# A graph network on one core: the weighted one-hots of the second half written slot by slot, with the records in f32

## Chip, cores and metric

The kernel runs on one core of one Trainium2 chip. The metric is device time in microseconds (us), from three runs. Engine names are those of the profile: PE is TensorE (PEld its weight loads), DVE is VectorE, ACT is ScalarE, POOL is GpSimd, SP is SyncE.

## What is computed

Two message-passing layers over a graph of 3125 nodes and 53125 edges, all vectors 128 wide. Cut to what matters:

```python
# edges are sorted by dst; x is [3125, 128], edge_attr is [53125, 128]
agg0 = segment_sum(x[dst] * edge_weight[:, None], src)
x1   = layernorm(x + agg0 @ W0)
agg1 = segment_sum(edge_attr, dst)
h    = layer_norm(relu(concat([x1, agg1, u]) @ W1 + b1), g1, be1)
h    = layer_norm(relu(h @ W2 + b2), g2, be2)
out  = layernorm(x1 + h @ W3 + b3)
```

`agg0` gathers by dst and sums by src, the other way round than the edges are sorted. The kernel never gathers. It builds blocks of the weighted adjacency matrix from one-hot rows by matmul, and multiplies `x` by them.

## The kernel before

The nodes are cut into 25 tiles of 125 (`TILES`, `W`). Every engine has an instruction stream of its own, written out by hand, and semaphores tie the streams together; nothing is reordered by a scheduler.

**First half, `window_step` and `keep`, one step for each of 25 windows.** A window holds the 2304 edges that contain all the edges of one dst tile, as 128 partitions by 18. DVE gives every edge a rank within its bucket (the tile of its src), and PE sorts the edges by matmul into *records*: for each partition and each of 26 slots four fields, the source node within its tile, the target node within its tile, and the edge weight as two f16 parts. ACT copies each window's records from PSUM into the array `records` (L478 to L485, two ACTIVATE instructions; each value is written twice in a row, as an f16 pair) and then the sum of `edge_attr` into `agg1` (L487). ACT also makes 11 of the 18 one-hots of each window (L461, L466), DVE the other 7 (L715).

**Second half, `tile_steps`, one step for each of 25 tiles and four more to drain.** In step `b` PE builds the 25 adjacency blocks of tile `b` (`blocks`, L971: for each slot two f16 matmuls of a target one-hot with a weighted source one-hot, one for each weight part), ACT copies them to SBUF in groups of four (`keep_adj`, L513), and PE multiplies `x` by them (`aggregate`, L981, f32). Between these lie the four layer stages of earlier tiles, one of each: matmuls (L1020 to L1025), sums (L836, L840), statistics (L849, L855) on DVE, `std`, `normed` and the turned copies on ACT (L552, L565, L531, L534).

DVE works one tile ahead. In step `b` it makes, for tile `b + 1`, in this order: the source one-hots (`source_one_hot`, L742: all 26 slots by 128 nodes in one TENSOR_TENSOR compare, 3328 f16 elements per partition), the target one-hots (`target_one_hot`, L738, the same), the first weighted set (`weigh` with k = 0, L747: source one-hots times weight part), then the normalisation of the layers, then the second weighted set (`weigh` with k = 1), then `rstd` and `offset` (L861, L865). All operands of the four big instructions are f16 pairs, which is why `records` holds every value twice. `tgt1h` and `weighted` have two buffers each, `src1h` one. The first tile is made before the loop, once the last window's records are in (L759 to L776).

PE starts tile `b` when `tgt1h` and both parts of `weighted` are there (L963, L964). DVE may write a buffer for tile `b + 1` when PE has built the blocks of tile `b - 1` (L737, L746). Steps 4 to 23 run in a hardware loop of two steps a turn (L274), so there the addresses of `records` come from a register.

Of the kernel before, what the change touches and what calls it, by code (L numbers as in the profile page):

```python
# [21 lines left out]
F16 = mybir.dt.float16  # L22
BF16 = mybir.dt.bfloat16
ALU = mybir.AluOpType
ACT = mybir.ActivationFunctionType
AX = mybir.AxisListType

P = 128
# [5 lines left out]
TILES = N_NODES // W  # L34
# [5 lines left out]
B = TILES + 1  # L40
SLOTS = TILES + 1
PARTS = 2
W_SCALE = 4096.0
FIELDS = 2 + PARTS
# [3 lines left out]
PAIR = 2  # L48
# [15 lines left out]
def wait_count(engine, semaphore, count):  # L64

    if isinstance(count, int) and count <= 0:
        return
    engine.wait_ge(semaphore, count)
# [5 lines left out]
def gnn(nc, x, src, dst, edge_attr, edge_weight, w0, u, w1, b1, g1, be1, w2, b2, g2, be2, w3, b3, out):  # L74
    with ExitStack() as ctx:
        def sb(name, shape, dt=F32):
            return ctx.enter_context(nc.sbuf_tensor(name, shape, dt))
# [10 lines left out]
        node_no = sb("node_no", [P, P], F16)  # L88
# [55 lines left out]
        def carve(parts, shape, dt=F32):  # L144
            n = 1
            for k in shape:
                n *= k
            words = n if dt in (F32, I32) else -(-n // 2)
            at = taken[0]
            taken[0] += words  # L150
            assert taken[0] <= ARENA
            flat = arena[0:parts, at:at + words]
            flat = flat if dt == F32 else flat.bitcast(dt)[:, 0:n]
            if len(shape) == 2:
                return flat.rearrange("p (a b) -> p a b", b=shape[1])
            return flat
# [8 lines left out]
        assert (TILES - 1) % RING == 0  # L165
        taken[0] = J * D
        tgt1h, weighted = [None, None], [None, None]
        tgt1h[0], src1h = carve(P, [SLOTS, P], F16), carve(P, [SLOTS, P], F16)
        weighted[0] = [carve(P, [SLOTS, P], F16) for _ in range(PARTS)]
        assert taken[0] <= RING * J * D  # L170
        taken[0] = RING * J * D
# [2 lines left out]
        adj = [carve(W, [GROUP * W]) for _ in range(3)]  # L174
# [10 lines left out]
        in_set = [sb(f"in_set{i}", [P, B * J, 2], F16) for i in range(PAIR)]  # L185
        count = [sb(f"count{i}", [P, B, J], F16) for i in range(PAIR)]
        own_count = sb("own_count", [P, B, J], F16)
        records = sb("records", [P, TILES, FIELDS, SLOTS, 2], F16)
        agg1 = sb("agg1", [D, TILES, W])
        extra0 = sb("extra0", [P, TILES, D])  # L190
        x1_kept = extra0[0:W]
# [9 lines left out]
        agg1_own = sb("agg1_own", [D, W])  # L201
# [20 lines left out]
        names = """iota number rank_no ones before ident zeroed eps dst_in sampled below below_n start_sum start_f start bucket_end node_no  # L222
            x_in weights_in u_rep ones_bf row_mm row row_steps setup checked in_set count base own_count rank at_rank values at_node lo1_now distance at_node_act
            rec_mm agg1_mm records agg1 cover cover_sum flag_f flag
            tgt1h src1h weighted adj_mm adj agg_mm agg0 agg1_own
            layer_mm relu sums stats mean_var std rstd offset normed result turn_mm turned kept
            gen_turn gen_zeroed gen_in gen_x gen_dve gen_mm gen_step gen_own gen_own_mm gen_done step""".split()
        s = {n: sem(f"s_{n}") for n in names}
# [61 lines left out]
        sources, targets, weights = (win_src, src), (win_dst, dst), (win_w, edge_weight)  # L290
# [154 lines left out]
        def _(act):  # L445
# [28 lines left out]
            def keep_sums(g, p):  # L474
                act.wait_ge(s["rec_mm"], g + 1)
                by_bucket = rec_ps[p][:, 0:FIELDS * B].rearrange("p (b f) -> p b f", f=FIELDS)

                nc.scalar.activation(  # L478
                    records[:, 0:TILES, :, bass.ds(g, 1), :].rearrange("p t f a c -> p t f (a c)"),
                    by_bucket[:, 0:TILES, :].unsqueeze(3).to_broadcast([P, TILES, FIELDS, 2]), ACT.Copy) \  # L480
                    .then_inc(s["records"], 1)

                nc.scalar.activation(
                    records[:, bass.ds(g, 1), :, TILES:SLOTS, :].rearrange("p a f s c -> p (a f) (s c)"),
                    by_bucket[:, TILES:B, :].rearrange("p c f -> p f c").to_broadcast([P, FIELDS, 2]), ACT.Copy).then_inc(s["records"], 1)  # L485
                act.wait_ge(s["agg1_mm"], g + 1)
                nc.scalar.activation(cols(agg1, g), agg1_ps[p][:, 0:W], ACT.Copy).then_inc(s["agg1"], 1)  # L487

# [88 lines left out]
        def _(dve):  # L577
# [145 lines left out]

            edge_windows(dve, window_step)

            def from_records(b, k):

                one = records[:, bass.ds(b, 1), k, :, :].rearrange("p a s c -> p (a s) c")
                return one.unsqueeze(2).to_broadcast([P, SLOTS, P // 2, 2])

            def by_pairs(rows):
                return rows.rearrange("p s (n c) -> p s n c", c=2)
# [2 lines left out]

            def target_one_hot(b, p):
                wait_count(dve, s["adj_mm"], BATCHES * (b - 1))  # L737
                TT(by_pairs(tgt1h[p]), from_records(b, 1), every_node, ALU.is_equal).then_inc(s["tgt1h"], 1)  # L738

            def source_one_hot(b):  # L740
                wait_count(dve, s["weighted"], PARTS * b)
                TT(by_pairs(src1h), from_records(b, 0), every_node, ALU.is_equal).then_inc(s["src1h"], 1)  # L742

            def weigh(b, p, k):
                dve.wait_ge(s["src1h"], b + 1)
                wait_count(dve, s["adj_mm"], BATCHES * (b - 1))  # L746
                TT(by_pairs(weighted[p][k]), by_pairs(src1h), from_records(b, 2 + k), ALU.mult).then_inc(s["weighted"], 1)  # L747

            dve.wait_ge(s["checked"], 4 * len(PART_ENDS))
            nc.vector.tensor_reduce(cover[:, 0:1], covered[:], AX.X, ALU.add).then_inc(s["cover"], 1)
# [3 lines left out]
            TS(cover[:, 1:2], cover[:, 1:2], float(P), None, ALU.is_gt).then_inc(s["cover"], 1)  # L756


            dve.wait_ge(s["records"], 2 * TILES)  # L759
            dve.wait_ge(s["agg1_mm"], TILES - 1)  # L760
            dve.wait_ge(s["node_no"], 1)
            dve.wait_ge(s["zeroed"], 1)
            target_one_hot(0, 0)
            source_one_hot(0)
            weigh(0, 0, 0)
            dve.wait_ge(s["cover_sum"], 1)
            TS(flag_f[:, 0:1], flag_ps[0:1, 0:1], float(N_EDGES), None, ALU.not_equal).then_inc(s["flag_f"], 1)
# [13 lines left out]
            with dve.If(general > 0):  # L781
# [28 lines left out]
                with dve.Fori(0, TILES) as t:  # L810
# [2 lines left out]
                    own_x = x_sb[:, bass.ds(t, 1), :].rearrange("p a f -> p (a f)")  # L813
                    TT(own_x, own_x, gen0_ps[0:W, 0:D], ALU.add).then_inc(s["gen_own"], 1)
                    dve.wait_ge(s["gen_own"], 2 * t + 2)
                TT(by_pairs(tgt1h[0]), from_records(0, 1), every_node, ALU.is_equal).then_inc(s["gen_zeroed"], 1)
                for k in range(PARTS):
                    nc.vector.memset(weighted[0][k], 0.0).then_inc(s["gen_zeroed"], 1)
                dve.wait_ge(s["gen_zeroed"], 3 + PARTS)
# [2 lines left out]

            def tile(b, p, new, lo, hi):
                more = new and not (isinstance(b, int) and b == TILES - 1)
                if more:
                    source_one_hot(b + 1)
                if more:
                    target_one_hot(b + 1, 1 - p)
                    weigh(b + 1, 1 - p, 0)
# [55 lines left out]
        def _(pe):  # L885
# [17 lines left out]
            def window_step(g, k):  # L903
                p = k % PAIR
                new_part = isinstance(g, int) and g + 1 in PART_ENDS
                if not new_part:
                    count_ranks(g + 1, 1 - p)

                pe.wait_ge(s["at_rank"], g + 1)
                pe.wait_ge(s["values"], g + 1)  # L910
                wait_count(pe, s["records"], 2 * (g - PAIR + 1))
                for j in range(J):
                    i = MM(rec_ps[p][:, 0:FIELDS * B], at_rank[p][:, j // 2, :, j % 2], values[p][:, j, :],  # L913
                           start=(j == 0), stop=(j == J - 1))
                i.then_inc(s["rec_mm"], 1)

                pe.wait_ge(s["at_node"], g + 1)
                pe.wait_ge(s["at_node_act"], g + 1)
                pe.wait_ge(s_attr_in[k], 16 * (g // RING + 1) if isinstance(g, int) else 16 + 4 * (g - k))
                wait_count(pe, s["agg1"], g - PAIR + 1)  # L920
                for j in range(J):
                    i = MM(agg1_ps[p][:, 0:W], attr[k][:, j * D:(j + 1) * D], at_node[p][:, j, :],  # L922
                           start=(j == 0), stop=(j == J - 1))
                i.then_inc(s["agg1_mm"], 1)
                if new_part:
                    count_ranks(g + 1, 1 - p)
# [148 lines left out]
```

## Time and profile before

| | |
|---|---|
| median of 3 runs | 483.32 us (483.02 to 483.85) |
| the profiled execution | 484.41 us |
| its span, first to last instruction | 482.8 us |
| busy, PE / DVE / ACT / POOL | 87% / 86% / 67% / 12% |
| mean granted clock of TensorE | 0.951 |

The profiled execution took 484.41 us, of which 482.8 us is the span that the trace covers; 1.6 us lies around it. In a timeline row the first two numbers are the start and the time from the start of the first to the end of the last instruction of the row, in us; `xN` is how many instructions it merges, and a bracket tells how long the engine sat idle before it and what released it. The duration of a DVE or ACT instruction reaches past the start of the next one; the time from one start to the next, called the *pitch* below, is what an instruction costs its engine.

### The profile page before, as it was taken

What the parts mean: (1) busy time and instruction counts of PE and PEld (TensorE: products, weight loads), DVE (VectorE), ACT (ScalarE), POOL (GpSimd) and SP (SyncE); (2) the same over time, 40 slices, a digit from 0 to 9 for tenths busy, and PEclk for the clock granted to TensorE, in tenths of its full rate; (3) what the DMA queues carried; (4) which work ended last, traced back from release to release, by engine and by line L of the source; (5) the groups of instructions that cost most, each with busy time, mean ns of one, the idle gap of its engine ahead of it and who ended that gap; (6) DMA issues with size and microseconds to landing.
All of it is one profiled execution on the core that took longest, in us unless ns stands there. A gap on an engine that the chain in (4) does not pass through costs nothing.

```text
span 482.8 us, 12599 instructions
## 1 busy us (share of the span) xinstructions
PE 418.2 (87%) x4338; PEld 393.9 (82%) x4338; DVE 416.7 (86%) x657; ACT 321.2 (67%) x873; POOL 56.0 (12%) x77
## 2 busy tenths in 40 slices
PE   0639883989988888799999999999999999999943
PEld 0529782978878787699999999999999999999931
DVE  4599999999999999999988888988898898888133
ACT  2285838588888886255676667776667777666731
POOL 5444510000000000693000000000000000000000
PEclk9978995899999999899999999999999999999965
DMA  4466735755555520000000000000000000000000
GB/s 120 109 215 191 229 109 176 278 198 188 195 195 195 195 98 0 1 1 2 2 7 7 7 7 8 9 9 7 7 7 7 7 12 7 7 7 7 7 12 17
DMA packets 17725, 34.52 MB, mean 72 GB/s; under 512 B 6794, under 2 KB 14484, under 8 KB 14484
## 3 DMA queue, kind: packets, MB, share of 16 engines
q1 hardware_dynamic: 15940, 33.53, 20.5%
q0 software_dynamic: 1312, 0.38, 0.7%
q8 instruction: 30, 0.49, 0.4%
q10 hardware_dynamic: 432, 0.03, 0.1%
q14 instruction: 11, 0.09, 0.1%
HBM read 32.33 MB, written 1.60 MB: 70 GB/s over the span
## 4 chain that ended last, share of the span: by engine, by line
PE 58%; DVE 28%; issue 9%; DMA 2%; ACT 1%; DVEq 1%; POOLq 1%; POOL 0%
PE bank L981 30%; PE bank L971 15%; DVE count L674 5%; DVE arena L715 4%; DVE rank_all L700 4%; DVE arena L712 4%; PE bank L1025 3%; DVE own_count L691 2%; PE bank L922 2%; PE bank L990 2%; PE bank L1002 1%; PE bank L1022 1%; PE bank L1023 1%; PE bank L1020 1%; DMA dst_all<-in_dst 1%
## 5 line engine op out<-in xcount | busy, mean ns | idle before, releaser
L981 PE MATMUL bank<-arena,x_sb 125*128 125x125 f32 x1250 | 160.4, 279 | 0.0
L981 PEld LDWEIGHTS bank<-arena,x_sb 125*128 125x128 f32 x1250 | 147.2, 192 | 2.7
L513 ACT ACTIVATE arena<-bank 125x500 f32<-125x500 f32 (+1 forms) x175 | 94.4, 546 | 68.5 <-PE bank L971 36.6
L922 PE MATMUL bank<-arena 128*128 128x125 f32 x900 | 111.5, 285 | 0.7
L922 PEld LDWEIGHTS bank<-arena 128*128 128x128 f32 x900 | 107.4, 199 | 2.6 <-issue 1.7
L747 DVE TENSOR_TENSOR arena<-arena,records 128x3328 f16<-128x3328 f16 x50 | 95.3, 1907 | 0.0
L971 PE MATMUL bank<-arena 128*128 128x125 f16 x1300 | 85.1, 220 | 3.1 <-DVE arena L747 3.1
L461 ACT ACTIVATE arena<-number,lo_now 128x125 f32<-128x125 f32 x275 | 82.4, 386 | 0.8
L971 PEld LDWEIGHTS bank<-arena 128*128 128x128 f16 x1300 | 79.6, 99 | 3.8 <-issue 3.2
L742 DVE TENSOR_TENSOR arena<-records,node_no 128x3328 f16<-128x3328 f16 x25 | 48.4, 1935 | 3.9 <-issue 3.3
L738 DVE TENSOR_TENSOR arena<-records,node_no 128x3328 f16<-128x3328 f16 x25 | 47.8, 1913 | 0.0
L913 PEld LDWEIGHTS bank<-arena 128*128 128x128 f16 x450 | 23.5, 103 | 28.4 <-issue 17.0
L913 PE MATMUL bank<-arena 128*128 128x104 f16 x450 | 27.1, 219 | 16.9 <-DVE arena L712 16.9
L466 ACT ACTIVATE arena<-arena,ones 128x1375 f32<-128x1375 f32 x25 | 36.1, 1443 | 0.8
L712 DVE TENSOR_TENSOR arena<-rank_all,rank_no 128x2304 f16<-128x2304 f16 x25 | 33.4, 1336 | 0.0
L836 DVE TENSOR_TENSOR to_norm<-bank,x_sb 125x128 f32<-125x128 f32 x25 | 7.3, 291 | 29.6 <-PE bank L1025 29.4
L565 ACT ACTIVATE normed<-to_norm,offset,rstd 125x128 f32<-125x128 f32 x69 | 29.2, 484 | 3.3 <-DVE offset L865 2.7
L674 DVE TENSOR_TENSOR_SCAN count<-scan_mask,in_set 128x468 f16<-128x468 f16 x26 | 29.3, 1127 | 0.1
L898 PE MATMUL bank<-count,before 128*128 128x468 f16 x26 | 10.2, 393 | 21.8 <-DVE count L674 21.8
L705 DVE TENSOR_TENSOR arena<-in_set,field 128x1872 f16<-128x1872 f16 x25 | 28.1, 1125 | 0.0
L715 DVE TENSOR_TENSOR arena<-number,dst_lo 128x875 f32<-128x875 f32 x25 | 26.6, 1063 | 0.0
L487 ACT ACTIVATE agg<-bank 128x125 f32 (+1 forms) x25 | 6.9, 276 | 27.3 <-PE bank L922 27.3
(117 smaller groups left out, 438.4 us busy)
## 6 DMA issues: line engine op xcount, KB each, us to landing
arena<-in_edge_attr SPq DMA_DIRECT2D x25, 1152.0 KB, 5.2
x_sb<-in_x SPq DMA_DIRECT2D x1, 1562.5 KB
out<-result SPq DMA_DIRECT2D x25, 62.5 KB
win_src<-in_src SPq DMA_DIRECT2D x24, 9.0 KB, 2.9
win_w<-in_edge_weight POOLq DMA_DIRECT2D x24, 9.0 KB, 2.6
win_dst<-in_dst POOLq DMA_DIRECT2D x17, 9.0 KB, 3.5
dst_all<-in_dst SPq DMA_DIRECT2D x1, 207.5 KB
w_sb<-in_L_gnn_W SPq DMA_DIRECT2D x2, 64.0 KB
```

Source lines behind the costliest of these rows:

```text
L461: i = nc.scalar.activation(distance[:, j, :], node_no_f, ACT.Abs, scale=-1.0, bias=lo1_now[p][:, j:j + 1])
L513: nc.scalar.activation(adj[k][:, 0:n], adj_ps[k][0:W, 0:n], ACT.Copy).then_inc(s["adj"], 1)
L674: nc.vector.tensor_tensor_scan(count[p][:].rearrange("p b j -> p (b j)"), scan_mask[:].rearrange("p b j -> p (b j)"), in_set[p][:, :, 0], ...
L712: TT(at_rank[p], rank.rearrange("p (h c) -> p h c", c=2).unsqueeze(2).to_broadcast(halves), rank_no[:].unsqueeze(1).to_broadcast(halves), ...
L715: TT(at_node[p][:, ON_ACT:J, :], node_no_f.unsqueeze(1).to_broadcast([P, J - ON_ACT, W]), cols(dst_lo1, g)[:, ON_ACT:J].unsqueeze(2).to_br ...
L738: TT(by_pairs(tgt1h[p]), from_records(b, 1), every_node, ALU.is_equal).then_inc(s["tgt1h"], 1)
L742: TT(by_pairs(src1h), from_records(b, 0), every_node, ALU.is_equal).then_inc(s["src1h"], 1)
L747: TT(by_pairs(weighted[p][k]), by_pairs(src1h), from_records(b, 2 + k), ALU.mult).then_inc(s["weighted"], 1)
L913: i = MM(rec_ps[p][:, 0:FIELDS * B], at_rank[p][:, j // 2, :, j % 2], values[p][:, j, :], start=(j == 0), stop=(j == J - 1))
L922: i = MM(agg1_ps[p][:, 0:W], attr[k][:, j * D:(j + 1) * D], at_node[p][:, j, :], start=(j == 0), stop=(j == J - 1))
L971: i = MM(adj_ps[k][:, c * W:(c + 1) * W], tgt1h[p][:, at, :], weighted[p][part][:, at, 0:W], start=(at == slot and part == 0), stop=(at == ...
L981: i = MM(agg0_ps[p][:, 0:W], x_sb[:, slot, :], adj[ORDER[p][q]][:, c * W:(c + 1) * W], start=(slot == 0), stop=(slot == TILES - 1))
```

## The change

DVE no longer makes source one-hots. Each of the two weighted sets is made from the node numbers directly: for each of the 26 slots one TENSOR_SCALAR over 128 nodes, which compares `node_no` with the slot's source node and multiplies by the slot's weight part. Both are per-partition scalars read from `records` (pointer operands). `records` becomes f32, holds each value once and has three fields; the target nodes move to an array of their own, `targets_of`, as f16 pairs. ACT writes a window's records with six instructions in place of two, and the counts that others wait for rise from 2 to 6 a window. `src1h` and its semaphore go. PE's instructions stay as they are.

```diff
--- before.py
+++ after.py
@@ -165,7 +165,7 @@
         assert (TILES - 1) % RING == 0
         taken[0] = J * D
         tgt1h, weighted = [None, None], [None, None]
-        tgt1h[0], src1h = carve(P, [SLOTS, P], F16), carve(P, [SLOTS, P], F16)
+        tgt1h[0] = carve(P, [SLOTS, P], F16)
         weighted[0] = [carve(P, [SLOTS, P], F16) for _ in range(PARTS)]
         assert taken[0] <= RING * J * D
         taken[0] = RING * J * D
...
@@ -185,7 +185,8 @@
         in_set = [sb(f"in_set{i}", [P, B * J, 2], F16) for i in range(PAIR)]
         count = [sb(f"count{i}", [P, B, J], F16) for i in range(PAIR)]
         own_count = sb("own_count", [P, B, J], F16)
-        records = sb("records", [P, TILES, FIELDS, SLOTS, 2], F16)
+        records = sb("records", [P, TILES, FIELDS - 1, SLOTS])
+        targets_of = sb("targets_of", [P, TILES, SLOTS, 2], F16)
         agg1 = sb("agg1", [D, TILES, W])
         extra0 = sb("extra0", [P, TILES, D])
         x1_kept = extra0[0:W]
...
@@ -475,14 +476,15 @@
                 act.wait_ge(s["rec_mm"], g + 1)
                 by_bucket = rec_ps[p][:, 0:FIELDS * B].rearrange("p (b f) -> p b f", f=FIELDS)
 
-                nc.scalar.activation(
-                    records[:, 0:TILES, :, bass.ds(g, 1), :].rearrange("p t f a c -> p t f (a c)"),
-                    by_bucket[:, 0:TILES, :].unsqueeze(3).to_broadcast([P, TILES, FIELDS, 2]), ACT.Copy) \
-                    .then_inc(s["records"], 1)
-
-                nc.scalar.activation(
-                    records[:, bass.ds(g, 1), :, TILES:SLOTS, :].rearrange("p a f s c -> p (a f) (s c)"),
-                    by_bucket[:, TILES:B, :].rearrange("p c f -> p f c").to_broadcast([P, FIELDS, 2]), ACT.Copy).then_inc(s["records"], 1)
+                for to, of in ((slice(0, 1), by_bucket[:, :, 0:1]), (slice(1, FIELDS - 1), by_bucket[:, :, 2:FIELDS])):
+                    nc.scalar.activation(records[:, 0:TILES, to, bass.ds(g, 1)].rearrange("p t f a -> p t (f a)"),
+                                         of[:, 0:TILES, :], ACT.Copy).then_inc(s["records"], 1)
+                    nc.scalar.activation(records[:, bass.ds(g, 1), to, TILES:SLOTS].rearrange("p a f s -> p (a f) s"),
+                                         of[:, TILES:B, :].rearrange("p c f -> p f c"), ACT.Copy).then_inc(s["records"], 1)
+                nc.scalar.activation(targets_of[:, 0:TILES, bass.ds(g, 1), :].rearrange("p t a c -> p t (a c)"),
+                                     by_bucket[:, 0:TILES, 1:2].to_broadcast([P, TILES, 2]), ACT.Copy).then_inc(s["records"], 1)
+                nc.scalar.activation(targets_of[:, bass.ds(g, 1), TILES:SLOTS, :].rearrange("p a s c -> p (a s) c"),
+                                     by_bucket[:, TILES:B, 1:2].to_broadcast([P, 1, 2]), ACT.Copy).then_inc(s["records"], 1)
                 act.wait_ge(s["agg1_mm"], g + 1)
                 nc.scalar.activation(cols(agg1, g), agg1_ps[p][:, 0:W], ACT.Copy).then_inc(s["agg1"], 1)
 
...
@@ -723,9 +725,9 @@
 
             edge_windows(dve, window_step)
 
-            def from_records(b, k):
-
-                one = records[:, bass.ds(b, 1), k, :, :].rearrange("p a s c -> p (a s) c")
+            def targets(b):
+
+                one = targets_of[:, bass.ds(b, 1), :, :].rearrange("p a s c -> p (a s) c")
                 return one.unsqueeze(2).to_broadcast([P, SLOTS, P // 2, 2])
 
             def by_pairs(rows):
...
@@ -735,18 +737,15 @@
 
             def target_one_hot(b, p):
                 wait_count(dve, s["adj_mm"], BATCHES * (b - 1))
-                TT(by_pairs(tgt1h[p]), from_records(b, 1), every_node, ALU.is_equal).then_inc(s["tgt1h"], 1)
-
-            def source_one_hot(b):
-                wait_count(dve, s["weighted"], PARTS * b)
-                TT(by_pairs(src1h), from_records(b, 0), every_node, ALU.is_equal).then_inc(s["src1h"], 1)
+                TT(by_pairs(tgt1h[p]), targets(b), every_node, ALU.is_equal).then_inc(s["tgt1h"], 1)
 
             def weigh(b, p, k):
-                dve.wait_ge(s["src1h"], b + 1)
                 wait_count(dve, s["adj_mm"], BATCHES * (b - 1))
-                TT(by_pairs(weighted[p][k]), by_pairs(src1h), from_records(b, 2 + k), ALU.mult).then_inc(s["weighted"], 1)
-
-
+                for slot in range(SLOTS):
+                    source, weight = (records[:, bass.ds(b, 1), f, slot:slot + 1].rearrange("p a s -> p (a s)")
+                                      for f in (0, 1 + k))
+                    i = TS(weighted[p][k][:, slot, :], node_no[:], source, weight, ALU.is_equal, ALU.mult)
+                i.then_inc(s["weighted"], 1)
 
             dve.wait_ge(s["checked"], 4 * len(PART_ENDS))
             nc.vector.tensor_reduce(cover[:, 0:1], covered[:], AX.X, ALU.add).then_inc(s["cover"], 1)
...
@@ -756,12 +755,11 @@
             TS(cover[:, 1:2], cover[:, 1:2], float(P), None, ALU.is_gt).then_inc(s["cover"], 1)
 
 
-            dve.wait_ge(s["records"], 2 * TILES)
+            dve.wait_ge(s["records"], 6 * TILES)
             dve.wait_ge(s["agg1_mm"], TILES - 1)
             dve.wait_ge(s["node_no"], 1)
             dve.wait_ge(s["zeroed"], 1)
             target_one_hot(0, 0)
-            source_one_hot(0)
             weigh(0, 0, 0)
             dve.wait_ge(s["cover_sum"], 1)
             TS(flag_f[:, 0:1], flag_ps[0:1, 0:1], float(N_EDGES), None, ALU.not_equal).then_inc(s["flag_f"], 1)
...
@@ -822,8 +820,6 @@
 
             def tile(b, p, new, lo, hi):
                 more = new and not (isinstance(b, int) and b == TILES - 1)
-                if more:
-                    source_one_hot(b + 1)
                 if more:
                     target_one_hot(b + 1, 1 - p)
                     weigh(b + 1, 1 - p, 0)
...
@@ -908,7 +904,7 @@
 
                 pe.wait_ge(s["at_rank"], g + 1)
                 pe.wait_ge(s["values"], g + 1)
-                wait_count(pe, s["records"], 2 * (g - PAIR + 1))
+                wait_count(pe, s["records"], 6 * (g - PAIR + 1))
                 for j in range(J):
                     i = MM(rec_ps[p][:, 0:FIELDS * B], at_rank[p][:, j // 2, :, j % 2], values[p][:, j, :],
                            start=(j == 0), stop=(j == J - 1))
```

On DVE, tile step 3, the last one before the hardware loop, where it makes tile 4 (`arena` is the memory in which `tgt1h`, `weighted` and `src1h` lie). Before:

```order
L742 TENSOR_TENSOR arena<-records,node_no 128x3328
L738 TENSOR_TENSOR arena<-records,node_no 128x3328
L747 TENSOR_TENSOR arena<-arena,records 128x3328
L836 TENSOR_TENSOR to_norm<-bank,x_sb 125x128
L849 BN_STATS stats<-to_norm 125x6 x3
L855 BN_AGGR mean_var<-stats 125x2 x3
L747 TENSOR_TENSOR arena<-arena,records 128x3328
L861 RECIPROCAL rstd<-std 125x3
L865 SCALAR_TENSOR_TENSOR offset<-mean_var,rstd 125x3
```

and now:

```order
L740 TENSOR_TENSOR arena<-targets_of,node_no 128x3328
L747 TENSOR_SCALAR arena<-node_no,records 128x128 x26
L832 TENSOR_TENSOR to_norm<-bank,x_sb 125x128
L845 BN_STATS stats<-to_norm 125x6 x3
L851 BN_AGGR mean_var<-stats 125x2 x3
L747 TENSOR_SCALAR arena<-node_no,records 128x128 x26
L857 RECIPROCAL rstd<-std 125x3
L861 SCALAR_TENSOR_TENSOR offset<-mean_var,rstd 125x3
```

Three instructions of 3328 elements became 52 of 128. In the hardware loop an addressing instruction (`ISA`) stands ahead of every one of them, here at the loop's head:

```order
L275 ISA
L740 ISA
L740 TENSOR_TENSOR arena<-targets_of,node_no 128x3328
L747 ISA
L747 TENSOR_SCALAR arena<-node_no,records 128x128
```

The last two rows stand there 52 times for each tile.

On ACT, window step 2 of the first half. Before:

```order
L457 ACTIVATE lo_now<-dst_lo 128x18
L461 ACTIVATE arena<-number,lo_now 128x125 x11
L466 ACTIVATE arena<-arena,ones 128x1375
L478 ACTIVATE records<-bank 128x100x2
L483 ACTIVATE records<-bank 128x4x2
L487 ACTIVATE agg<-bank 128x125
```

and now:

```order
L458 ACTIVATE lo_now<-dst_lo 128x18
L462 ACTIVATE arena<-number,lo_now 128x125 x11
L467 ACTIVATE arena<-arena,ones 128x1375
L480 ACTIVATE records<-bank 128x25
L482 ACTIVATE records<-bank 128x1
L480 ACTIVATE records<-bank 128x25x2
L482 ACTIVATE records<-bank 128x2
L484 ACTIVATE targets_of<-bank 128x25x2
L486 ACTIVATE targets_of<-bank 128x2
L489 ACTIVATE agg<-bank 128x125
```

Four ACTIVATE instructions are added ahead of the copy of `agg1`; in the loop that follows each has an addressing instruction ahead of it.

## Rows read from the trace of the kernel before

**Rows 1.** Span and mean granted clock of the core.

```profile
core 0: 482.8 us, clock 0.951
```

**Rows 2.** The chain that ended last, by engine.

```profile
PE 58%; DVE 28%; issue 9%; DMA 2%; ACT 1%; DVEq 1%; POOLq 1%; POOL 0%
```

**Rows 3.** Windows, first and second half: length, busy us of PE, PEld, DVE, ACT, POOL; clock.

```profile
100.00:150.00 50.00, 44.24 (x445) 39.83 (x444) 50.00 (x56) 43.37 (x129) 0.00 (x0) 1.00 0.53 189
250.00:350.00 100.00, 100.00 (x1124) 97.54 (x1122) 87.85 (x152) 70.70 (x183) 0.00 (x0) 1.00 0.03 8
```

**Rows 4.** Groups by line, DVE: out<-in, shapes, count, busy us, mean ns, idle before.

```profile
L747 DVE TENSOR_TENSOR arena<-arena,records 128x3328 f16<-128x3328 f16 x50 | 95.3, 1907 | 0.0
...
L836 DVE TENSOR_TENSOR to_norm<-bank,x_sb 125x128 f32<-125x128 f32 x25 | 7.3, 291 | 29.6 <-PE bank L1025 29.4
```

**Rows 5.** Timeline, DVE, a little over one tile step of the second half.

```profile
331.32 0.17 DVE L861 RECIPROCAL rstd<-std 125x4 f32<-125x4 f32 x1
...
331.74 1.89 DVE L742 TENSOR_TENSOR arena<-records,node_no 128x3328 f16<-128x3328 f16 x1
333.55 1.89 DVE L738 TENSOR_TENSOR arena<-records,node_no 128x3328 f16<-128x3328 f16 x1
335.35 1.89 DVE L747 TENSOR_TENSOR arena<-arena,records 128x3328 f16<-128x3328 f16 x1
338.03 0.29 DVE L836 TENSOR_TENSOR to_norm<-bank,x_sb 125x128 f32<-125x128 f32 x1 [0.80 <-PE bank L1025]
338.25 0.29 DVE L840 TENSOR_TENSOR to_norm<-bank,extra 125x128 f32<-125x128 f32 x1
...
339.80 1.89 DVE L747 TENSOR_TENSOR arena<-arena,records 128x3328 f16<-128x3328 f16 x1
341.60 0.17 DVE L861 RECIPROCAL rstd<-std 125x4 f32<-125x4 f32 x1
...
342.31 1.89 DVE L742 TENSOR_TENSOR arena<-records,node_no 128x3328 f16<-128x3328 f16 x1 [0.34 <-issue]
```

**Rows 6.** Timeline, DVE, the drain: TENSOR_SCALAR with two pointer operands.

```profile
463.93 0.86 DVE L873 TENSOR_SCALAR normed<-to_norm,mean_var,rstd 125x128 f32<-125x128 f32 x3
464.70 0.34 DVE L878 TENSOR_SCALAR result<-to_norm,mean_var,rstd 125x128 f32<-125x128 f32 x1
```

**Rows 7.** Timeline, DVE, preparing: TENSOR_SCALAR with constants; last row: group by form.

```profile
22.92 0.22 DVE L617 TENSOR_SCALAR dst_q<-win_dst 128x108 f32<-128x108 int32 x1 [4.54 <-DMA win_dst<-in_dst]
23.05 0.21 DVE L618 TENSOR_SCALAR src_q<-win_src 128x108 f32<-128x108 int32 x1
23.17 0.21 DVE L619 TENSOR_SCALAR w_scaled<-win_w 128x108 f32<-128x108 f32 x1
...
L619 DVE TENSOR_SCALAR w_scaled<-win_w 128x324 f32<-128x324 f32 x1 | 0.3, 324 | 0.0
```

**Rows 8.** Groups by line, ACT: with two pointer operands and with none.

```profile
L534 ACT ACTIVATE turned<-bank,be_sb,g_sb 128x125 f32<-128x125 f32 x50 | 20.6, 474 | 2.8 <-PE bank L990 2.8
...
L531 ACT ACTIVATE turned<-bank 128x125 f32<-128x125 f32 x25 | 7.0, 281 | 1.9 <-PE bank L990 1.9
```

**Rows 9.** Timeline, ACT, the end of a window step.

```profile
137.77 0.34 ACT L478 ACTIVATE records<-bank 128x200 f32 x1
138.00 0.16 ACT L483 ACTIVATE records<-bank 128x8 f32 x1
139.01 0.28 ACT L487 ACTIVATE agg<-bank 128x125 f32 x1 [0.85 <-PE bank L922]
```

**Rows 10.** Timeline, DVE, between the halves.

```profile
192.33 1.89 DVE L738 TENSOR_TENSOR arena<-records,node_no 128x3328 f16<-128x3328 f16 x1
...
198.15 1.90 DVE L747 TENSOR_TENSOR arena<-arena,records 128x3328 f16<-128x3328 f16 x1
200.17 2.40 DVE L742 TENSOR_TENSOR arena<-records,node_no 128x3328 f16<-128x3328 f16 x1
```

**Rows 11.** Timeline, PE, the first blocks of tiles 0 and 24.

```profile
200.20 3.45 PE L971 MATMUL bank<-arena 128*128 128x125 f16 x34 [3.13 <-DVE arena L747]
...
447.83 1.04 PE L971 MATMUL bank<-arena 128*128 128x125 f16 x16
```

More of the change, by code:

```diff
@@ L224, in gnn @@
             rec_mm agg1_mm records agg1 cover cover_sum flag_f flag
-            tgt1h src1h weighted adj_mm adj agg_mm agg0 agg1_own
+            tgt1h weighted adj_mm adj agg_mm agg0 agg1_own
             layer_mm relu sums stats mean_var std rstd offset normed result turn_mm turned kept
@@ L815, in _ @@
                     dve.wait_ge(s["gen_own"], 2 * t + 2)
-                TT(by_pairs(tgt1h[0]), from_records(0, 1), every_node, ALU.is_equal).then_inc(s["gen_zeroed"], 1)
+                TT(by_pairs(tgt1h[0]), targets(0), every_node, ALU.is_equal).then_inc(s["gen_zeroed"], 1)
                 for k in range(PARTS):
```

## The prediction

> **What bounds the kernel now.** I read the chain that ended last first: 58% of it is PE and 28% DVE [rows 2]. The two halves differ, so the windows come next [rows 3]. In the first half DVE is busy for 50.00 of 50 us and PE for 44: DVE sets the pace. In the second half PE is busy for 100.00 of 100 us and DVE for 87.85: PE sets the pace, and DVE, which works one tile ahead, has time to spare. The groups say where that spare time lies: DVE idles 29.6 us in all ahead of L836, 29.4 of it waiting for PE's layer matmuls, and nothing ahead of L747 [rows 4]; inside a step it waits 0.80 us there [rows 5]. So less work on DVE in the second half can gain almost nothing, and more work costs nothing until DVE's work for one tile exceeds PE's; from there on each added us counts once per tile.
>
> How far away is that point? One step by its starts [rows 5]: the three big instructions from 331.74 take 1.81 us each by pitch (333.55 - 331.74), and the fourth from 339.80 to 341.60 as much, 7.2 us. The normalisation takes 339.80 - 338.03 = 1.77 us. `rstd`, `offset` and what lies up to the next big one take 0.42 us (331.32 to 331.74) in one step of a loop turn and 0.71 us (341.60 to 342.31) in the other, 0.56 on average. Sum 9.6 us of DVE. The tiles come every (447.83 - 200.20) / 24 = 10.3 us [rows 11]. DVE has less than 1 us of room.
>
> **The change on DVE, second half.** Per tile it removes three big instructions (source one-hots, two weighted sets), 3 x 1.81 = 5.43 us, and adds 52 TENSOR_SCALAR over 128 elements with two pointer operands. What stays is 1.81 + 1.77 + 0.56 = 4.14 us. So a tile costs DVE 4.14 + 52 x s, with s the pitch of one such instruction, and everything hangs on s. At the old 10.3 to 10.6 us per tile s would have to be 0.12 us.
>
> The nearest rows are four instructions of almost this form in the drain: TENSOR_SCALAR, two operations, two pointer operands, 128 elements, but f32 [rows 6]. From first to fourth they take (464.70 - 463.93) / 3 = 0.257 us each. This is the upper bound, unless addressing adds to it: f16 will not be slower than f32. The lower side comes from TENSOR_SCALAR with constants [rows 7]: at 108 elements (23.17 - 22.92) / 2 = 0.125 us, and from 108 to 324 elements the duration grows from 0.21 to 0.324 us, 0.53 ns an element. At 128 elements that is 0.135 us in f32. If f16 halves the time per element it is 0.10 us, with pointers for nothing. The difference between 0.257 and 0.135 I put down to the pointers, 0.061 us each. ACT shows the same sort of price: the copy with two pointers takes 474 ns, the one with none 281 [rows 8], 97 ns a pointer. A fixed price per instruction does not shrink with the type of the data. Only the part per element does, 128 x 0.53 / 2 = 0.034 us. So I take **s = 0.223 us**, nearest to the rows that have pointers. Then 52 x s = 11.6 us and a tile costs DVE 15.7 us, 5.2 more than PE needs. DVE becomes the bound of the second half.
>
> A rule speaks the other way. The Trainium skill, in "VectorE: DVE Perf Modes", the section on the TRN2 errata, gives VectorE 58 cycles plus the elements over the mode's factor at 0.96 GHz, and its tier table lets a 16-bit `tensor_scalar` run at factor 4; an estimate by that page is 94 ns an instruction, 9.0 us a tile, and no loss at all. The rows with pointers are at 257 ns in f32, where the same formula with factor 2 would make 127, so the trace sides against it here.
>
> In the hardware loop each of the 52 has an addressing instruction ahead of it. Between L836 and L840 the program has a register and an addressing instruction, and the pitch there is 0.22 us; behind L840, with none, it is 0.21 [rows 5]. At this pitch addressing costs 0.01 us at most, and with s = 0.223 I put it at nothing: it runs ahead while the engine works. Three instructions (register, addressing, work) fit into 0.22 us there, so the pair fits into 0.223 as well; no row tells how far below that a pair could go, and none shows 26 pairs in a row.
>
> **Sum, against the profiled span of 482.8 us [rows 1].** The last window's records come about 0.3 us later (below), so DVE starts the second half at 192.6 in place of 192.33 [rows 10]. Target one-hots 1.8, first weighted set 26 x 0.223 = 5.8, the flag 0.4 (198.15 - 192.33 - 3 x 1.81), second set 5.8: tile 0 is ready at about 206.5, where PE now starts at 200.2 [rows 11]. Step 0 has no layers: 1.8 + 11.6 = 13.4. POOL works at this time, and DVE's big instruction took 2.40 in place of 1.89 us beside it [rows 10]; I add 2 us. Tile 1 is ready at 221.9. Then 23 steps of 15.7 us, less 1 for the shorter layers of the first: tile 24 is ready at 582.8. Before, PE began tile 24 at 447.83 and 35.0 us followed. I add 3 us to that, since the clock will be down when PE begins and `offset` of the tile before comes only after the second weighted set, not 1.5 us ahead. The span is then 621 us. Around it lie 1.6 us, and the profiled execution stood 1.1 us above the median, so the forecast is **622 us**, +139.
>
> DVE must not find new waits for this to hold. It reaches L836 0.56 + 1.8 + 5.8 = 8.2 us into a step. PE's layers come after blocks, a wait for `normed` (some 2 us after `offset`) and the turned copies, which I put at 6 to 8 us, so there is little or no wait. PE is idle for 5 us a tile, its clock may fall in each, and slow matmuls may take 2 us more; that lies within the idle time.
>
> **ACT, first half.** Four more small instructions a window. The two now there start 0.23 us apart and the second lasts 0.16 [rows 9]; the first gets smaller, 200 elements to 50. Bounds are nothing and 4 x 0.16 = 0.64 us, I take 0.3. It costs nothing: ACT then waits 0.85 us for PE ahead of the copy of `agg1` [rows 9], and DVE, the bound there, waits for neither. Without that cover it would be 25 x 0.3 = 7 us. Only the last window's 0.3 us shows. The higher counts of the semaphore change nothing by themselves.
>
> **The rivals.**
> 1. *No loss*: pointers cost nothing beside other work and f16 halves the rest, s = 0.10. DVE needs 4.14 + 5.3 = 9.4 us a tile, under PE's 10.3, PE stays the bound and tile 0 is ready at 192.6 + 1.8 + 0.4 + 5.3 = 200.1, as before: 483 us. It decides at s = 0.12. For it speaks only the row with constants [rows 7]. Against it: two pointers in f32 cost 0.12 us more than that row allows.
> 2. *f16 brings nothing* with pointers: s = 0.257, a tile 17.5 us. There are 2 x 26 + 24 x 52 = 1300 such instructions, so 10 ns of s are 13 us: 622 + 1300 x 0.034 = 666 us. The only rows with pointers are these.
> 3. *The f32 rows with pointers ran at half the rate of those with constants*: then 0.068 us of the 0.122 are elements and the pointers cost 0.054 together; f16 pairs would win 0.068, s = 0.19, 579 us. No row tells this from the forecast. With both gains s nears 0.13 to 0.16, 500 to 540 us, still slower.
> 4. *The clock stays down.* PE idles in every tile. The first blocks of the second half, after such a pause, took 3.45 us for 34, 0.10 each, later ones 1.04 for 16, 0.055 each by pitch (1.04 less one duration of 0.22, over 15) [rows 11]. At that pace PE needs some 19 us a tile, more than DVE: about 700 us. Against it: a PE that busy had its clock at full in [rows 3]. The page "TensorE: Matmul & The Clock Gate" of the Trainium skill, Part 1, calls the throttled state the default, which activity releases. Or *addressing holds the engine up*, s = 0.3: 720 us.
>
> **How the numbers follow.** Forecast (s from 0.21 to 0.235) 0.55; rival 2 0.20; rival 3 near 0.19 0.10, its lower end 0.05; rival 4 0.06; rival 1 0.04, which holds both "the same" 0.03 and a gain of a little over 0.2% by an earlier start 0.01. A measurement of this kernel can tell about 0.2% from no change. The range of 565 to 680 us is s from 0.18 to 0.268: forecast and rivals 2 and 3 and no more. Slower 0.96.
>
> **What would show it.** TENSOR_SCALAR L747 in 1300 pieces, starts 0.22 us apart; DVE busy all through the second half; PE waiting some 5 us a tile for the weighted sets, busy share near 65% there; the tile's period 15.7 us; the first half unchanged to within 1 us, ACT's wait ahead of `agg1` down from 0.85 to about 0.5; the clock falling in places. A period near 10.5 us or a DVE still waiting at L836 would make the prediction wrong, and so would a PE that is busy all the time at 19 us a tile.

## The result, and the profile after

The changed kernel takes 622.44 us (median of 4 runs, 621.32 to 623.02), the one before 483.17 us beside it. The ratio is 1.288, with a 95% interval of 1.285 to 1.291. The profiled execution of the changed kernel took 621.32 us; its span is 619.7 us.

The page of the changed kernel: busy time, the chain that ended last, and the two groups that matter on DVE and PE.

```profile
span 619.7 us, 14881 instructions
PE 466.4 (75%) x4338; PEld 432.8 (70%) x4338; DVE 569.3 (92%) x1882; ACT 319.8 (52%) x973; POOL 44.0 (7%) x77
...
PEclk9979879999999687988887888878788788878895
...
DVE 61%; issue 16%; PE 13%; DVEq 5%; ACT 1%; DMA 1%; POOLq 1%; POOL 0%; ACTq 0%
...
L747 DVE TENSOR_SCALAR arena<-node_no,records 128x128 f16<-128x128 f16 x1300 | 297.9, 312 | 0.0
L967 PE MATMUL bank<-arena 128*128 128x125 f16 x1300 | 110.1, 254 | 90.3 <-issue 76.8
```

The chain has turned round against [rows 2]: DVE 61%, PE 13%. The 1300 TENSOR_SCALAR instructions last 312 ns each and keep DVE busy for 297.9 us, where the three big instructions of a tile took 5.43 us of pitch, some 136 us in 25 tiles. PE now idles 90.3 us ahead of its blocks. The trace puts 76.8 of them down to "issue", that is, to no releaser that it shows; what PE waits for is read from the timelines below, where it starts as DVE's second set ends.

Windows, in the columns of [rows 3]:

```profile
100.00:150.00 50.00, 44.26 (x445) 39.88 (x443) 50.00 (x56) 44.76 (x160) 0.00 (x0) 1.00 0.53 190
250.00:350.00 100.00, 77.42 (x740) 73.62 (x741) 97.38 (x410) 45.61 (x123) 0.00 (x0) 0.88 0.02 5
```

In the first half nothing moved: DVE is at 50.00 us of 50 in both, ACT at 44.76 against 43.37 us. In the second half DVE has gone from 87.85 to 97.38 us of 100 and PE from 100.00 to 77.42, at a mean granted clock of 0.88.

The end of one tile step on DVE and the whole of the next, the counterpart of [rows 5]:

```profile
402.39 5.86 DVE L747 TENSOR_SCALAR arena<-node_no,records 128x128 f16<-128x128 f16 x26
...
408.61 1.89 DVE L740 TENSOR_TENSOR arena<-targets_of,node_no 128x3328 f16<-128x3328 f16 x1
410.42 5.88 DVE L747 TENSOR_SCALAR arena<-node_no,records 128x128 f16<-128x128 f16 x26
416.21 0.28 DVE L832 TENSOR_TENSOR to_norm<-bank,x_sb 125x128 f32<-125x128 f32 x1
416.41 0.28 DVE L836 TENSOR_TENSOR to_norm<-bank,extra 125x128 f32<-125x128 f32 x1
416.61 0.86 DVE L845 BATCH_NORM_STATS2 stats<-to_norm 125x6 f32<-125x128 f32 x4
417.64 0.38 DVE L851 BATCH_NORM_AGGREGATE mean_var<-stats 125x2 f32<-125x6 f32 x4 [0.17 <-DVE stats L845]
417.94 5.86 DVE L747 TENSOR_SCALAR arena<-node_no,records 128x128 f16<-128x128 f16 x26
423.71 0.17 DVE L857 RECIPROCAL rstd<-std 125x4 f32<-125x4 f32 x1
423.92 0.16 DVE L861 SCALAR_TENSOR_TENSOR offset<-mean_var,rstd 125x4 f32<-125x4 f32 x1
424.52 1.89 DVE L740 TENSOR_TENSOR arena<-targets_of,node_no 128x3328 f16<-128x3328 f16 x1 [0.44 <-issue]
```

The row of 26 is 5.88 us long and its instructions last 0.31, so the starts are (5.88 - 0.31) / 25 = 0.223 us apart. The wait ahead of L836 (L832 now) that [rows 5] had (0.80 us) is gone. DVE idles in this step only 0.17 us, for a result of its own, and 0.44 us ahead of the next L740, where the hardware loop turns round and [rows 5] had 0.34. PE at the same place, its first blocks of a tile:

```profile
408.35 1.84 PE L967 MATMUL bank<-arena 128*128 128x125 f16 x16 [3.61 <-issue]
...
411.14 2.10 PE L967 MATMUL bank<-arena 128*128 128x125 f16 x18
...
416.70 1.16 PE L967 MATMUL bank<-arena 128*128 128x125 f16 x18
```

DVE's second set ends at 408.25 (402.39 + 5.86) and PE begins the tile at 408.35, after 3.61 us of idle time. Its first 16 matmuls take 1.84 us, where the last tile's took 1.04 before [rows 11]: the granted clock is 0.50 there (1.2 GHz, from 408.30 to 410.20). By 416.70 it is back at 1.00 (2.4 GHz), and 18 matmuls take 1.16 us. This does not happen in every tile: in 11 of the tiles 1 to 24 the first blocks ran at full pace or close to it. The slow clock lies inside the time in which PE would otherwise wait; the experiment on PE's work below tests that.

### The profile page after: what moved, and what is told of

Read it like the earlier page. It is cut to its first block, busy times and chain, and to the rows that moved or that the text cites. A ratio compares the mean times of both kernels' runs of the same rounds, so it can differ in the third digit from the quotient of the medians.

```text
span 619.7 us, 14881 instructions
## 1 busy us (share of the span) xinstructions
PE 466.4 (75%) x4338; PEld 432.8 (70%) x4338; DVE 569.3 (92%) x1882; ACT 319.8 (52%) x973; POOL 44.0 (7%) x77
## 4 chain that ended last, share of the span: by engine, by line
DVE 61%; issue 16%; PE 13%; DVEq 5%; ACT 1%; DMA 1%; POOLq 1%; POOL 0%; ACTq 0%
DVE arena L747 35%; PE bank L977 4%; DVE count L676 4%; DVEq L747 4%; DVE arena L717 3%; DVE arena L714 3%; DVE rank_all L702 3%; DVE stats L845 3%; PE bank L967 2%; DVE arena L740 2%; DVE own_count L693 2%; PE bank L918 2%; DVE mean_var L851 1%; PE bank L1021 1%; PE bank L986 1%
## 5 line engine op out<-in xcount | busy, mean ns | idle before, releaser
L747 DVE TENSOR_SCALAR arena<-node_no,records 128x128 f16<-128x128 f16 x1300 | 297.9, 312 | 0.0
L967 PE MATMUL bank<-arena 128*128 128x125 f16 x1300 | 110.1, 254 | 90.3 <-issue 76.8
L977 PE MATMUL bank<-arena,x_sb 125*128 125x125 f32 x1250 | 170.1, 288 | 0.6 <-ACT arena L515 0.6
L967 PEld LDWEIGHTS bank<-arena 128*128 128x128 f16 x1300 | 101.5, 118 | 95.7 <-issue 94.2
L977 PEld LDWEIGHTS bank<-arena,x_sb 125*128 125x128 f32 x1250 | 155.5, 200 | 4.6 <-issue 1.9
L515 ACT ACTIVATE arena<-bank 125x500 f32<-125x500 f32 (+1 forms) x175 | 91.7, 538 | 87.0 <-PE bank L967 46.5
L740 DVE TENSOR_TENSOR arena<-targets_of,node_no 128x3328 f16<-128x3328 f16 x25 | 47.3, 1891 | 4.9 <-issue 2.4
L909 PEld LDWEIGHTS bank<-arena 128*128 128x128 f16 x450 | 23.5, 103 | 28.3 <-issue 17.0
L714 DVE TENSOR_TENSOR arena<-rank_all,rank_no 128x2304 f16<-128x2304 f16 x25 | 33.6, 1343 | 0.0
L986 PE MATMUL bank<-ident,normed 125*128 125x125 f32 x75 | 20.5, 402 | 9.8 <-DVE normed L869 8.4
L702 DVE TENSOR_REDUCE rank_all<-own_count 128x468 f16 (+1 forms) x25 | 25.0, 1000 | 0.1
L1021 PE MATMUL bank<-w_sb,turned 128*125 128x128 f32 x100 | 21.2, 299 | 2.1 <-ACT turned L536 2.1
```

What stands on the lines that cost most here:

```text
L515: nc.scalar.activation(adj[k][:, 0:n], adj_ps[k][0:W, 0:n], ACT.Copy).then_inc(s["adj"], 1)
L702: nc.vector.tensor_reduce(rank, own_count[:].rearrange("p b j -> p j b"), AX.X, ALU.max) \
L714: TT(at_rank[p], rank.rearrange("p (h c) -> p h c", c=2).unsqueeze(2).to_broadcast(halves), rank_no[:].unsqueeze(1).to_broadcast(halves), ...
L740: TT(by_pairs(tgt1h[p]), targets(b), every_node, ALU.is_equal).then_inc(s["tgt1h"], 1)
L747: i = TS(weighted[p][k][:, slot, :], node_no[:], source, weight, ALU.is_equal, ALU.mult)
L967: i = MM(adj_ps[k][:, c * W:(c + 1) * W], tgt1h[p][:, at, :], weighted[p][part][:, at, 0:W], start=(at == slot and part == 0), stop=(at == ...
```

## The experiments

All are edits of the changed kernel but the last, which is one of the kernel before.

**One pointer operand in place of two.**

```diff
-i = TS(weighted[p][k][:, slot, :], node_no[:], source, weight, ALU.is_equal, ALU.mult)
+i = TS(weighted[p][k][:, slot, :], node_no[:], source, 1.0, ALU.is_equal, ALU.mult)
```

> The weight is the constant 1.0 in place of the second pointer operand (so the blocks are unweighted; both sets are the same). Theory A (each pointer operand costs a fixed 0.06 us): starts of L747 0.16 us apart, a tile 12.6 us, 543 us in all. Rival B (one price for having pointers at all): starts stay at 0.22, 622 us. Rival C (the price is split unevenly, or the pointers overlap): something between, to be read as a pitch.

Measured: 541.6 us (2 runs, ratio 1.121, 1.111 to 1.131).

```profile
356.51 4.32 DVE L747 TENSOR_SCALAR arena<-node_no,records 128x128 f16<-128x128 f16 x26
```

With a duration of 0.252 us that is (4.32 - 0.25) / 25 = 0.163 us a start, 0.060 less than with two. Rival B has fallen. In step 0, ahead of the hardware loop, where the addresses are fixed, 52 such instructions take 8.54 us, again 0.163 each, so addressing has no part in this.

**No pointer operand.**

```diff
+i = TS(weighted[p][k][:, slot, :], node_no[:], float(slot), 1.0, ALU.is_equal, ALU.mult)
```

> Both scalars are constants (slot number and 1.0), same 52 instructions of 128 elements; the one-hots are then not of the edges, and no addressing instructions stand in the loop. Theory A: starts 0.10 us apart, DVE needs 9.4 us a tile, under PE's 10.4, DVE waits for the layers again and the time is 483 to 490 us. Rival (the price is that of a small two-operation instruction, not of pointers): 0.22 us and 622 us.

Measured: 486.08 us (3 runs, ratio 1.0056, 1.0033 to 1.0079). The timeline of DVE:

```profile
352.12 2.71 DVE L747 TENSOR_SCALAR arena<-node_no 128x128 f16<-128x128 f16 x26
...
356.99 2.74 DVE L747 TENSOR_SCALAR arena<-node_no 128x128 f16<-128x128 f16 x26
360.68 0.29 DVE L832 TENSOR_TENSOR to_norm<-bank,x_sb 125x128 f32<-125x128 f32 x1 [0.95 <-PE bank L1021]
```

(2.74 - 0.19) / 25 = 0.102 us a start (0.101 in the other set), and DVE waits for PE again, 0.95 us where it waited 0.80 before [rows 5]. So the second pointer costs 0.060 us, the first 0.061, and what is left is 0.102. This is the condition of the prediction's rival 1, and the loss goes with it. The time stays 2.6 us above the kernel before. In the profiled executions the spans differ by 1.8 us, and all of that lies at the start: the second set of tile 0 takes 5.73 us beside POOL's work, and PE's first blocks begin at 202.00 in place of 200.20.

```profile
202.00 3.40 PE L967 MATMUL bank<-arena 128*128 128x125 f16 x34 [6.26 <-DVE arena L747]
```

**The node numbers in f32.**

```diff
+nodes_f32 = sb("nodes_f32", [P, P])
-i = TS(weighted[p][k][:, slot, :], node_no[:], source, weight, ALU.is_equal, ALU.mult)
+i = TS(weighted[p][k][:, slot, :], nodes_f32[:], source, weight, ALU.is_equal, ALU.mult)
```

> The node numbers that L747 reads are f32 in place of f16, the output stays f16. Theory A (f16 halves the time per element, 128 elements are 0.034 us in f16 and 0.068 in f32): starts 0.257 us apart, 17.5 us a tile, 666 us. Rival (the type of the input makes no difference, the 0.034 us between this kernel and the f32 rows of before come from elsewhere): 0.223 and 622 us.

Measured: 662.33 us (2 runs, ratio 1.370, 1.367 to 1.374).

```profile
354.81 6.72 DVE L750 TENSOR_SCALAR arena<-nodes_f,records 128x128 f16<-128x128 f32 x26
```

(6.72 - 0.35) / 25 = 0.255 us a start, the 0.257 of the drain's rows [rows 6] met again. The input's type is worth 0.032 us a start.

**Half the elements.**

```diff
+i = TS(weighted[p][k][:, slot, 0:P // 2], node_no[:, 0:P // 2], source, weight, ALU.is_equal, ALU.mult)
```

> Each of the 52 instructions covers 64 of the 128 nodes; the other half of the four buffers is cleared once, which costs about 4 x 1.7 = 7 us ahead of the first tile. Half of the nodes' edges are then missing. Theory A (0.017 us for 64 elements in f16): starts 0.206 us apart, 1300 x 0.017 = 22 us less, 607 us with the clearing. If elements run at half that rate, 0.19 and 585; at a quarter, 0.157 and 542. If the pitch doesn't move, it is a floor of the issue: 629.

Measured: 601.37 us (2 runs, ratio 1.244, 1.241 to 1.247).

```profile
356.22 5.46 DVE L747 TENSOR_SCALAR arena<-node_no,records 128x64 f16<-128x64 f16 x26
```

(5.46 - 0.30) / 25 = 0.206 us: 64 elements are worth 0.017 us, 0.26 ns each in f16. The total lies 6 us under the 607 expected. Of these, 3.7 us are the clearing: it was priced at 7 us and took 1.63 for each two buffers, 3.3 in all. Another 1.3 lie in the two sets beside POOL, which lose 3.0 us here (7.92 and 5.96 in place of 5.46 each) and 4.3 in the changed kernel. The rest is open.

**No addressing ahead of the 52.**

```diff
-records[:, bass.ds(b, 1), f, slot:slot + 1]
+records[:, 0:1, f, slot:slot + 1]
```

> The scalars are always read from tile 0's records, so no addressing instruction stands ahead of the 52; the sums of tiles 1 to 24 are then those of tile 0's sources and weights. Theory A (the engine sets the pitch, addressing runs ahead): 0.223 us, 622 us, unchanged. Rival D (the sequencer sets it: addressing plus work): starts well below 0.223, 570 us or less.

Measured: 622.14 us (2 runs, ratio 1.288, 1.285 to 1.292), and the group is unchanged.

```profile
L747 DVE TENSOR_SCALAR arena<-node_no,records 128x128 f16<-128x128 f16 x1300 | 297.7, 310 | 0.0
```

The program has 1040 instructions fewer (52 in each of the 20 steps of the loop), and the time is the same. Addressing costs nothing at this pitch; rival D has fallen.

**One weighted set.**

```diff
-for slot in range(SLOTS):
+for slot in range(SLOTS if k == 0 else 1):
...
-... tgt1h[p][:, at, :], weighted[p][part][:, at, 0:W]
+... tgt1h[p][:, at, :], weighted[p][0][:, at, 0:W]
```

> The second weighted set is one instruction in place of 26, and PE multiplies by the first set twice (the second weight part is left out, PE's work is the same). DVE then needs 4.14 + 27 x 0.223 = 10.2 us a tile, just under PE's 10.4. Theory (DVE's surplus over PE is all there is): 485 to 495 us. If something else in the change cost time (records, idle clock), it stays well above 500.

Measured: 487.7 us (2 runs, ratio 1.010, 1.006 to 1.014). With DVE's work per tile back under PE's, the loss is gone but for 4.9 us. In the profiled executions the spans differ by 4.4 us. The start has 3.3 of them:

```profile
203.54 3.73 PE L967 MATMUL bank<-arena 128*128 128x125 f16 x34 [7.21 <-issue]
```

PE's first blocks begin at 203.54, not at 200.20. The other 1.1 us lie between there and tile 24, which PE begins at 452.27 in place of 447.83; their cause is open.

**POOL's bias rows left out.**

```diff
-for k in range(SPLIT):
-    nc.gpsimd.tensor_copy(row_part[k][:], rest[:]).then_inc(s["row_steps"], 1)
...
-nc.gpsimd.tensor_tensor(row_parts[:], row_sum[:], row_own[2][:], ALU.add).then_inc(s["row_steps"], 1)
+nc.gpsimd.memset(row_parts[:], 0.0).then_inc(s["row_steps"], N_ROW_STEPS)
```

> POOL's nine instructions on the bias rows between the halves are left out, the rows are zero (the biases of the layers are missing). The first two weighted sets took 8.44 and 7.61 us where 5.9 is usual. Theory (POOL at work slows these instructions): 5.9 each, 4.3 us less, 618 us, and DVE's rows before 196 us tell whether anything else does. Rival (the records just written by ACT or the clock do it): no change.

Measured (it is ten instructions, not nine, that one memset replaces): 618.21 us (4 runs, ratio 1.278, 1.274 to 1.283), against 621.19 and 622.14 of its neighbours on the same chip. DVE between the halves, in the changed kernel:

```profile
191.32 1.89 DVE L740 TENSOR_TENSOR arena<-targets_of,node_no 128x3328 f16<-128x3328 f16 x1
193.13 8.44 DVE L747 TENSOR_SCALAR arena<-node_no,records 128x128 f16<-128x128 f16 x26
...
201.78 7.61 DVE L747 TENSOR_SCALAR arena<-node_no,records 128x128 f16<-128x128 f16 x26
209.31 1.88 DVE L740 TENSOR_TENSOR arena<-targets_of,node_no 128x3328 f16<-128x3328 f16 x1
211.11 11.68 DVE L747 TENSOR_SCALAR arena<-node_no,records 128x128 f16<-128x128 f16 x52
222.71 1.88 DVE L740 TENSOR_TENSOR arena<-targets_of,node_no 128x3328 f16<-128x3328 f16 x1
```

and without POOL's work:

```profile
192.63 5.88 DVE L730 TENSOR_SCALAR arena<-node_no,records 128x128 f16<-128x128 f16 x26
...
198.72 5.87 DVE L730 TENSOR_SCALAR arena<-node_no,records 128x128 f16<-128x128 f16 x26
```

Both sets are back at 5.9 us: 4.3 us less together; the total shows 3.0 and 3.9 us less than its two neighbours.

**The records as before.** ACT writes f16 pairs with two instructions, and the pointer operands read f16.

```diff
-source, weight = (records[:, bass.ds(b, 1), f, slot:slot + 1].rearrange("p a s -> p (a s)")
-                  for f in (0, 1 + k))
+source, weight = (records[:, bass.ds(b, 1), f, slot, 0:1]
+                  for f in (0, 2 + k))
```

> The records stay as in the kernel before, f16 pairs written by two ACT instructions, and the pointer operands read f16 from them: the record part of the change undone alone. Theory (the ACT part costs nothing but 0.3 us once, pointers cost the same in f16): 621 to 623 us. If f32 scalars were worth something: starts above 0.223 and 10 ns is 13 us. If ACT's four instructions cost in the first half, it is up to 7 us faster.

Measured: 621.19 us (4 runs, ratio 1.287, 1.285 to 1.290), not to be told from the change (1.285 to 1.291), with starts 0.223 us apart again. The f32 records and ACT's four added instructions a window were neither needed for the pointers nor paid for. ACT in the changed kernel shows the cover still there:

```profile
136.76 0.19 ACT L480 ACTIVATE records<-bank 128x25 f32 x1
...
137.11 0.20 ACT L486 ACTIVATE targets_of<-bank 128x2 f32 x1
138.00 0.27 ACT L489 ACTIVATE agg<-bank 128x125 f32 x1 [0.69 <-PE bank L918]
```

The six start within 0.35 us (136.76 to 137.11), where the two of before start within 0.23 [rows 9].

**Less work for PE.**

```diff
-for part in range(PARTS):
+for part in range(1):
```

> PE leaves out the second matmul of each block (the second weight part is missing), 650 matmuls of 0.055 us or 1.4 us of PE's work a tile less; DVE still makes both sets. Theory (PE is off the path, it only waits): period 15.7, total within 2 us of 622. Rival (PE's slow clock after each pause is on the path somehow): 1.4 to 2.9 us a tile less, 555 to 590 us.

Measured: 620.25 us (2 runs, ratio 1.283, 1.280 to 1.286). Leaving out 1.4 us of PE's work a tile, some 36 us in all, moves the total by 2 us, which the intervals (1.280 to 1.286 and 1.285 to 1.291) hardly tell from nothing. Between the start and the drain PE and its clock (a mean of 0.816 there) are off the path.

**A cheaper first half for the kernel before.** One wait of the kernel before is left over: ACT's idle 0.85 us a window [rows 9], beside a DVE that is never idle there [rows 3].

```diff
-ON_ACT = 11
+ON_ACT = 12
```

> The kernel before (not the changed one) with 12 in place of 11 of a window's 18 one-hots made by ACT, 6 in place of 7 by DVE. DVE sets the pace of the first half with no idle time, and a one-hot costs it 1.06 / 7 = 0.15 us; ACT waits 0.85 us a window ahead of the copy of agg1 and a one-hot costs it 0.29 + 0.13 = 0.42. Theory (that wait is free time): 25 x 0.15 = 3.8 us less, 479.5 us. Rival (ACT's wait for issue and PE leave less than that): same, 482 to 485 us.

Measured: 480.53 us (6 runs) against 483.69 us of the kernel before (11 runs), ratio 0.9947, 0.9929 to 0.9965. That is 0.5% less, with an interval clear of 1, so it is a little faster than both kernels: 3.2 us less, where 3.8 was expected. DVE's and ACT's rows there:

```profile
129.49 1.34 DVE L712 TENSOR_TENSOR arena<-rank_all,rank_no 128x2304 f16<-128x2304 f16 x1
...
135.69 1.34 DVE L712 TENSOR_TENSOR arena<-rank_all,rank_no 128x2304 f16<-128x2304 f16 x1
```

```profile
142.25 0.16 ACT L483 ACTIVATE records<-bank 128x8 f32 x1
142.51 0.28 ACT L487 ACTIVATE agg<-bank 128x125 f32 x1
```

A window takes 6.20 us (135.69 - 129.49), where it took 6.33 before. ACT does not wait for PE ahead of L487 in this window. In others it still does a little:

```profile
ACT agg L487 <- PE bank L922: 1.7, 6, 0.3
```

From 90 to 150 us these are 6 waits, 0.3 us at most in one window, less than the 0.42 us that one more one-hot takes ACT. No run has a 13th.

## Why the prediction was right, and which terms missed

**The bound.** It said that DVE had less than 1 us of room a tile and that beyond it each us counts once per tile. With DVE's work under PE's (no pointers, one set) the time is 486.1 and 487.7 us; above it the time follows the pitch: 541.6, 601.4, 622.4 and 662.3 us at 0.163, 0.206, 0.223 and 0.255. From 0.163 to 0.255 that is 13 us for each 10 ns, as 1300 instructions make it.

**The pitch.** It was built as a fixed part, 0.061 us for each of two pointers, and elements at half the time of f32, 0.223 in all. Measured one by one: 0.102 without pointers, 0.060 and 0.061 for the pointers, 0.223 in all, and 0.032 between f16 and f32. The split of the 0.122 us between pointers and elements was the choice on which the forecast stood. Rival 3, with 0.054 for both pointers together, was open until these runs and falls with the 0.121 that they cost. Rival 2 (f16 brings nothing) falls with the f32 run: the type is worth 40 us. The second rival 4, addressing, falls with the fixed addresses.

**The rule set against the rows.** The trace had two pointers at 0.257 us in f32. The Trainium skill's formula in "VectorE: DVE Perf Modes" (errata section) makes 94 ns of 128 f16 elements at factor 4. The run without pointers has a pitch of 102 ns, so for that form the estimate is close to the pitch; each pointer adds 60 ns to it. The row with the same operands was the one to go by.

**The sum.** Tile 24 was forecast ready at 582.8 us. Here PE starts the blocks of tiles 1 and 24:

```profile
222.89 2.05 PE L967 MATMUL bank<-arena 128*128 128x125 f16 x18 [3.52 <-issue]
...
582.57 0.18 DVE L857 RECIPROCAL rstd<-std 125x4 f32<-125x4 f32 x1
...
582.77 1.04 PE L967 MATMUL bank<-arena 128*128 128x125 f16 x16 [3.31 <-issue]
```

It agrees to 0.1 us, in part by luck, since errors cancel. The start of the second half came at 191.32, 1.3 us ahead of the 192.6 forecast. The 0.3 us for late records is not in it: from DVE's last rank compare (L714, L712 before) to the first target one-hots it is 3.14 us (188.18 to 191.32), and it was 3.11 (189.22 to 192.33). The term for POOL was mis-sized and misplaced: "I add 2 us" to step 0, where step 0 ran undisturbed (52 in 11.68 us) and the two sets before it lost 4.3 us, because POOL's work began at 196 and ended at 206. Tile 1 was thus ready at 222.9, 1.0 us after its forecast, and the 23 steps from there took 359.9 us (15.65 each) in place of 360.9. The drain took 619.7 - 582.8 = 36.9 us, not 38, so the span was 1.1 us shorter than forecast. That the median of 622.44 lies within 0.5 us of 622 is luck too: the profiled execution lies 1.1 us below the median here, where the sum took it to lie 1.1 above, as before.

**Beside the path.** PE's wait was said to be some 5 us a tile and its busy share near 65%. The wait is 2.0 to 3.9 us, 3.2 on average, and the share is 77%. PE's work is stretched where the clock is low, which the prediction said could happen without cost. It put ACT's added instructions at 0.3 us a window and the wait ahead of `agg1` at about 0.5; the wait is 0.69, 0.16 less than before, so the four cost about half of what was said. Rival 4's clock that stays down did not come: the mean in the second half is 0.86 to 0.88, and each tile ends at the pace of before: its last 32 matmuls by `x` take 3.79 us, and took 3.79.

## What to carry to other kernels

Count instructions before elements: 3328 elements in one instruction cost 1.81 us, 0.070 for each slot, while one instruction per slot costs 0.102 us even with no pointer, and 0.223 with two. No run here has slots of more than 128 elements. An estimate from these rows: the fused form costs 2 x 0.190 us a slot and 0.52 ns for each element, the three big instructions 1.63 ns for each element, so the two would meet near 340 elements a slot. And read from the trace what sets the pace and how much room the others have. In this half it was PE, so nothing that DVE saves can show; DVE had less than 1 us of room in 10, and of the 6.2 us a tile that the change adds to it (52 x 0.223 less 5.43) all but that room did.

## What the runs showed of the hardware

Each pointer operand of a TENSOR_SCALAR on DVE costs 0.060 us of pitch, the same from f32 and from f16 memory. An addressing instruction ahead of each TENSOR_SCALAR costs nothing at a pitch of 0.223 us.

POOL's work slows DVE's one-input TENSOR_SCALAR in f16: 26 took 8.44 us beside POOL and 5.88 without it. The Trainium skill, "SBUF — State Buffer", section "Who interferes with whom", has the two engines share a port pair when DVE is in a two-port mode; the trace agrees in that DVE slows down beside POOL (8.44 us against 5.88), though it does not show the mode. What I had not expected is POOL's side. The same instruction of POOL in the kernel before, beside DVE's long instructions, and in the changed one, beside the short ones:

```profile
200.82 4.59 POOL L352 TENSOR_SCALAR row_own<-row_part,ident 3x384 bf16<-3x384 bf16 x1
```

```profile
197.88 1.25 POOL L353 TENSOR_SCALAR row_own<-row_part,ident 3x384 bf16<-3x384 bf16 x1
```

POOL finished its ten instructions in 9.7 us (196.33 to 205.98) in place of 23.8 (197.34 to 221.15). That it gets in between short instructions is my reading of it and not shown: no run here varies the length of DVE's instructions alone. The third TENSOR_SCALAR of POOL in the kernel before took 1.23 us although a long one of DVE ran beside it. It had begun first, at 215.47 against 215.79, so the order may count more than the length.
